# Causal masks as sixteen 32x32 identity blocks, and x transposed ahead of the values' weighing

### What is the reference?

```python
scores = jnp.einsum('bnlh,bnph->bnlp', qm, km) / np.sqrt(HEAD_DIM)
scores = jnp.where(mask, scores, MASK_FILL)
attn = jax.nn.softmax(scores, axis=-1)
out = jnp.einsum('bnlp,bnph->bnlh', attn, vm)
return out @ Wo.T + bo
```

### What does the change do?

A constant of 128 x 512 in bf16 (`above_diagonal`) takes the place of the triangle of 128 x 128. Its 32 rows of group r hold, for each quarter q of the queries, -1e30 where a key comes after the query. `mask_later_keys` fills a bank by four matmuls, each with one 32x32 block of the identity as weights, on row group r and column group q of the array, and 512 columns moving. Bank g takes row group g in l1a and (0, 2, 1, 3)[g] in l2a. In l2a all masks of a block now stand ahead of the scores of both halves. In `softmax_attention`, `transpose_x(i + 2)` moves from behind `transpose_p(i - 1, 1)` to ahead of `weigh_values(i - 2)`. The programs of ScalarE and VectorE are not changed.

```diff
-        step.sig(nc.gpsimd.memset(G.neg_upper[:, :], 0.0))
+        step.sig(nc.gpsimd.memset(G.above[:, :], 0.0))
...
-        step.sig(nc.gpsimd.affine_select(out=G.neg_upper[:, :], in_=G.neg_upper[:, :], compare_op=ALU.is_ge,
-                                         fill=-1e30, base=0, pattern=[[-1, P]], channel_multiplier=1))
...
         step.do(nc.gpsimd.tensor_copy(G.identb[:, :], G.ident[:, :]))
+        for r in range(4):
+            above = G.above[32 * r:32 * r + 32, :]
+            step.do(nc.gpsimd.affine_select(out=above, in_=above, compare_op=ALU.is_ge, fill=-1e30, base=0, pattern=[[32, 4], [-1, P]],
+                                            channel_multiplier=1))
...
                 else:
-                    nc.tensor.matmul(bank, G.identb[:, :], G.neg_upper[:, :].unsqueeze(1).to_broadcast([P, 4, P]),
-                                     start=True, stop=False)
+                    mask_later_keys(nc, G, bank, r)
...
             if mid:
                 transpose_p(i - 1, 0)
+            if new:
+                transpose_x(i + 2)
             if old:
                 weigh_values(i - 2)
             if mid:
                 transpose_p(i - 1, 1)
             if new:
-                transpose_x(i + 2)
                 project_q(i + 2)
...
+def mask_later_keys(nc, G, bank, r):
+
+    rows = slice(32 * r, 32 * r + 32)
+    for q in range(4):
+        nc.tensor.matmul(bank[32 * q:32 * q + 32, :], G.identb[rows, rows], G.above[rows, q * P:(q + 1) * P].unsqueeze(1).to_broadcast([32, 4, P]),
+                         start=True, stop=False)
...
         def scores(b):
             q = qk[b // 2 % 2]
             for u in range(2):
+                past(pe, (pt0_ready, pt1_ready)[u], b)
+                for g in (2 * u, 2 * u + 1):
+                    mask_later_keys(nc, G, psS[:, g * 512:(g + 1) * 512], (0, 2, 1, 3)[g])
+            for u in range(2):
                 pe.wait_ge(c_even, b // 2 * 4 + 2 * (u + 1))
                 pe.wait_ge(c_odd, b // 2 * 4 + 2 * (u + 1))
-                past(pe, (pt0_ready, pt1_ready)[u], b)
-                for g in (2 * u, 2 * u + 1):
-                    nc.tensor.matmul(psS[:, g * 512:(g + 1) * 512], G.identb[:, :],
-                                     G.neg_upper[:, :].unsqueeze(1).to_broadcast([P, 4, P]), start=True, stop=False)
                 for h in range(8 * u, 8 * u + 8):
...
-        G.triu, G.neg_upper = sb("triu", [P, P]), sb("neg_upper", [P, P], BF16)
+        G.triu, G.above = sb("triu", [P, P]), sb("above_diagonal", [P, 4 * P], BF16)
```

### What does the profiler show before the change?

One profiled execution on the slowest core, in us unless ns is written; L12 is line 12 of the kernel. 1 busy time (PEld: TensorE's weight loads), 2 busy tenths in 40 slices (PEclk: granted clock), 3 DMA queues, 4 the chain that ended last, 5 costly groups with the idle time before them and its releaser, 6 DMA issues. The chain is left out here.

```text
span 2493.0 us, 48623 instructions
## 1 busy us (share of the span) xinstructions
PE 2221.8 (89%) x17358; PEld 1814.4 (73%) x17360; DVE 1680.9 (67%) x3260; ACT 1318.5 (53%) x3083; POOL 805.3 (32%) x1019
## 2 busy tenths in 40 slices
PE   6979799999699797989999979999779897999875
PEld 5857587887476696778888658888567686788652
DVE  4767544774666586765677646666677785888858
ACT  4558635665477663542666443333476574445335
POOL 4656402333255442100233202222211100544365
PEclk9989879999899898979999999999889999999888
DMA  3000082113400000032211430000200002877711
GB/s 113 2 1 2 1 338 83 52 52 131 147 2 2 22 2 1 2 157 115 100 52 51 163 130 1 2 1 1 102 1 1 1 1 88 229 207 214 230 29 34
DMA packets 102933, 178.37 MB, mean 72 GB/s; under 512 B 59687, under 2 KB 71591, under 8 KB 97578
## 3 DMA queue, kind: packets, MB, share of 16 engines
q1 hardware_dynamic: 85514, 135.93, 16.4%
q0 software_dynamic: 9792, 28.85, 3.6%
q10 hardware_dynamic: 7392, 10.49, 1.2%
HBM read 112.44 MB, written 62.78 MB: 70 GB/s over the span
## 5 line engine op out<-in xcount | busy, mean ns | idle before, releaser
L2356 POOL TENSOR_TENSOR l2a_Pn<-l2a_Pn,l2a_rden 128x1024 f32<-128x1024 f32 x32 | 60.0, 1897 | 288.9 <-DVE l2a_rden L2595 288.9
L1630 ACT ACTIVATE l0f_w_parts<-l0f_W 128x512 fp32r (+1 forms) x117 | 90.4, 775 | 64.8 <-PE l0f_psG L1435 50.4
L1788 DVE TENSOR_TENSOR l0f_w_parts<-l0f_W,l0f_w_parts 128x512 fp32r<-128x512 f32 (+1 forms) x117 | 99.2, 867 | 37.7 <-ACT l0f_w_parts L1630 37.5
L1630 ACT ACTIVATE l1f_w_parts<-l1f_W 128x512 fp32r (+1 forms) x117 | 90.5, 774 | 63.1 <-PE l1f_psG L1435 50.3
L4188 POOL TENSOR_TENSOR l3x_Pn<-l3x_Pn,l3x_fac 128x616 f32<-128x616 f32 (+2 forms) x96 | 70.3, 761 | 150.3 <-DVE l3x_fac L4267 140.6
L1788 DVE TENSOR_TENSOR l1f_w_parts<-l1f_W,l1f_w_parts 128x512 fp32r<-128x512 f32 (+1 forms) x117 | 99.2, 867 | 12.6 <-ACT l1f_w_parts L1630 12.2
L1488 PE MATMUL l1f_psY<-l1f_W,l1f_XT_hT 128*128 (+1 forms) x440 | 104.2, 380 | 0.8 <-ACT l1f_XT_hT L1610 0.8
L883 ACT ACTIVATE l1a_att_Pn<-l1a_att_psS,l1a_att_nmx 128x128 f32<-128x128 f32 x256 | 91.8, 418 | 1.7 <-DVE l1a_att_nmx L1002 1.7
L883 ACT ACTIVATE l0x_Pn<-l0x_psS,l0x_nmx 128x128 f32<-128x128 f32 x256 | 91.7, 418 | 0.9 <-DVE l0x_nmx L1002 0.9
L706 POOL TENSOR_TENSOR l1a_att_Pn<-l1a_att_Pn,l1a_att_rden 128x512 f32<-128x512 f32 x64 | 66.5, 1039 | 72.1 <-DVE l1a_att_rden L1009 72.1
L1488 PEld LDWEIGHTS l1f_psY<-l1f_W,l1f_XT_hT 128*128 128x128 f32 x440 | 80.3, 190 | 10.8 <-issue 1.0
(11 more groups left out here) (883 smaller groups left out, 7652.5 us busy)
## 6 DMA issues: line engine op xcount, KB each, us to landing
relative_rows<-l3x_ext SPq DMA_DIRECT2D x32, 516.0 KB, 5.9
l1f_W<-in_l1f_w SPq DMA_DIRECT2D x9, 1536.0 KB, 20.1
l0f_W<-in_l0f_w SPq DMA_DIRECT2D x8, 1536.0 KB, 26.4
cumulative_rows<-l3x_cum SPq DMA_DIRECT2D x32, 384.0 KB, 3.4
l3x_K<-keys SPq DMA_DIRECT2D x16, 512.0 KB, 5.2
l3x_rel<-relative_rows SPq DMA_DIRECT2D x32, 231.0 KB
values<-l1f_W SPq DMA_DIRECT2D x11, 512.0 KB, 5.6
l3x_V<-values SPq DMA_DIRECT2D x16, 308.0 KB
```

The source lines that it names most:

```text
L1630: nc.scalar.activation(w_high[i], W[:, bass.ds(act_offsets[k] + o, m)], ACT.Copy).then_inc(high_ready, 1)
L1788: nc.vector.tensor_tensor(w_low[i], W[:, bass.ds(dve_offsets[k] + o, m)], w_high[i], ALU.subtract).then_inc(low_ready, 1)
L2356: nc.gpsimd.tensor_tensor(part, part, rden[b % 2][:, 8 * u:8 * u + 8].unsqueeze(2).to_broadcast([P, 8, P]), ALU.mult)\
```

### What were the times without the change?

| what | value |
|---|---|
| executions | 2498.01, 2488.06, 2493.70 us |
| median | 2493.7 us |
| span of the profiled execution | 2493.0 us |
| TensorE busy (PE) | 2221.8 us, 89% |
| VectorE busy (DVE) | 1680.9 us, 67% |
| ScalarE busy (ACT) | 1318.5 us, 53% |
| GpSimd busy (POOL) | 805.3 us, 32% |
| l0x, 152 to 289 us: PE busy, granted clock | 123.0 of 137 us, 0.97 |
| l1a, 664 to 810 us: PE busy, granted clock | 132.3 of 146 us, 0.99 |
| l2a, 1478 to 1766 us: PE busy, granted clock | 280.5 of 288 us, 1.00 |

### What did the forecast say?

The prediction took TensorE to bound the kernel where the change acts. From 2493.7 us it subtracted 9 (l1a masks) and 9.5 (l2a masks), with 0 for transpose and set-up, giving about 2475 us, between 2465 and 2488.

### Did it help?

Run time went down by 0.5%.

| | before | after |
|---|---|---|
| median of 5 executions | 2492.27 us (2488.06 to 2498.01) | 2481.43 us (2478.89 to 2483.89) |
| ratio | | 0.995, 95% interval 0.9935 to 0.9964 |
| span of the profiled execution | 2493.0 us | 2477.2 us |
| TensorE busy | 2221.8 us | 2197.7 us |
| steady block of l0x | 8.99 us | 9.01 us |

The kernel became 10.8 us faster (2492.27 - 2481.43). A block is timed from the start of its masks to the start of the next block's, and its figure is the median over a stage's blocks (in l2a of seven even and seven odd ones, counted from 0). The stretches from first to last block shrank by 6.7 us in l1a and by 5.1 us in l2a, 11.8 us together, which is the measured gain within its interval. The two profiled executions lie 15.8 us apart; the rest of that lies outside these two stretches, most of it in stages whose code is the same.

What follows compares the result with a forecast made beforehand.

Steps and rivals of the forecast that it cites:

- Sixteen pieces overlap: Masks in l1a and l2a: sixteen 32x32 pieces cost between 0.24 and 0.54 us, taken as 0.40.
- The rival: Masks: pieces run one by one at 0.24 us, 3.8 us a block, kernel 2584 us; slower by over 0.5% given 0.04.
- l1a: 9 us forecast: Masks in l1a: 0.96 us a block becomes 0.40, saving 0.56 us a block, 9 us in 16 blocks.
- l2a: 9.5 us forecast: Masks in l2a: two pairs, 1.06 us a block, become 0.40, saving 0.66 us a block, about 9.5 us in all.
- a reserve for the last two blocks alone: l2a saves only about 9.5 us, since its last two blocks have no projections to hide other waits behind.
- The earlier transpose: 0 forecast: l0x and l1a: TensorE's 0.54 us wait for ScalarE's copy of transposed x stays; worth about 0.
- The set-up: The wider mask constant is built during set-up, behind VectorE's statistics, and costs 0.

### Why was the prediction right on the whole, and which terms were off?

The change was forecast to bring the kernel to 2475 us, between 2465 and 2488, with 0.65 on faster by over half a per cent. It takes 2481.4 us, 10.8 us less than before (ratio 0.995, interval 0.9935 to 0.9964). The direction and the range held; the gain came out at 0.6 of the forecast 18.5 us. Whether it is more than half a per cent is not decided: the two medians differ by 0.43%, and the interval reaches from 0.36% to 0.65%.

**The main cause.** TensorE puts the causal masks down faster: sixteen 32x32 pieces on sixteen different parts of the array take 0.36 us a block in l1a where four 128x128 masks took 0.96, and 0.37 us in l2a where two pairs took 1.06. With the new masks alone and x transposed at its old place the kernel took 2481.7 us, the time of the whole change; with x transposed earlier and the old masks it took 2495.0 us against 2493.0, ratio 1.0007 with an interval of 0.9991 to 1.0022.

**Sixteen pieces overlap.** The forecast put them between 0.24 us (all side by side) and 0.54 us (one by one at the weighing's pace of 0.034 us a record) and took 0.40, the figure of l0x's four masks on row parts. They took 0.36, of which 0.31 lie behind the start of the last piece. That 0.40 came so near is in part luck: it is the duration of l0x's group, and from its start to the start of the scores that group takes 0.22 us (223.10 to 223.32); the pieces pay about 0.1 us on top for a change of the array's division, which the forecast left out. The rival, pieces that run one after the other at 0.24 us and cost 3.8 us a block, did not come. The Trainium skill, "TensorEngine Tiling (Array Packing)", section Theoretical Speedup, gives up to 16 times where both dimensions are small; here sixteen pieces of 512 columns took the time of 1.5 of the full masks at 0.24 us each, a factor of about 11 (16 times 0.24, divided by 0.36).

**l1a: 9 us forecast, 6.7 measured.** The forecast let each of sixteen blocks shrink by what the masks save. They save 0.60 us, but the block shrank by 0.48, from 9.74 to 9.26, and the third block not at all (9.94 us before, 9.96 after). Most of the difference between 0.60 and 0.48 stands just ahead of the masks: from the start of the output's projection to the first mask it took 0.86 us, to the first piece 0.96. A drain of TensorE between the full array and the divided one would look like this. Single matmuls show the same price in three places: where one matmul follows another on the same division of the array it starts 0.21 us later, and 0.31 us later from the full array to the pieces, from the pieces to the scores on row parts, and, before the change, from the full masks to those scores. So the old masks cost one such change ahead of the scores and the new ones two. l0x agrees, where masks on four row parts have always followed the same projection, and the stretch was 0.97 us before the change (222.13 to 223.10). The Trainium skill, "TensorEngine Tiling (Array Packing)", section Key Properties, says that changing the tiling mode drains TensorE; the 0.10 us in both stages agrees with that. No run changed the division alone: that the 0.10 us goes with the change of division is read from these rows, and that it is a drain is only argued.

**l2a: 9.5 us forecast, 5.1 measured.** This is the step that was mis-sized most. It treated TensorE as the bound of the whole block, with a reserve for the last two blocks alone. The masks and scores in fact got shorter by more than forecast, 0.91 us a block instead of 0.66: the masks by 0.69, and the scores by 0.22 (from 2.20 to 1.98 us), since both halves' masks now stand together and two changes of the array's division between the halves are gone. No run had the pieces without this new order, so the split between the two is read from the trace. But the even blocks shrank by 0.57 us and the odd ones by 0.16. The projections of q and k, which follow, need the banks that ScalarE and VectorE copy out, and those copies stand behind the softmax in the programs of both engines. The last of these waits, in odd and even blocks alike, is for VectorE's copy, which comes behind two maxima, two subtractions and two sums: it now ends 0.05 us ahead of the projection that needs its bank, where it ended 0.31 us ahead in an odd block before. With the old masks this chain just kept up, and the projections ran in 5.76 us; now TensorE comes to them earlier than the chain lets it go, and they take 6.07 us in even blocks and 6.52 in odd ones. In odd blocks the chain begins 0.43 us later than it could, because VectorE normalises the next pair of blocks (0.64 us) between the end of one block and the maxima of the next. With that normalising moved into a gap of VectorE the odd blocks fell from 19.27 to 18.85 us, as expected of that run (the kernel took 2475.6 us, with 12 us between single executions); the same move with the old masks left them at 19.43 us (ratio 0.9995, interval 0.9983 to 1.0008). So the lost part of the gain in odd blocks is shown by a run. That the 0.31 us still lost in every block is the wait for VectorE's copy is read from the trace alone; no run shortened that chain in the even blocks.

**The earlier transpose: 0 forecast, 0 measured.** The wait of 0.54 us ahead of q's projection, in l0x and l1a alike, names ScalarE's copy of the transposed x as its releaser. That copy had no idle time ahead of it; it came in its turn behind four exponentials and a copy of transposed P, for which ScalarE had waited 2.32 us for TensorE. Feeding it sooner only lets the transposed x lie longer in PSUM: with the change it was there by 727.75 us and was taken at 729.43. The wait stayed at 0.55 us, and with the transpose moved alone the blocks took 9.74 and 8.99 us, as before.

**The set-up.** The wider constant was forecast to cost nothing; the first matmul of the program starts at 16.2 us instead of 16.1.

### What carries over to other kernels?

A wait that names a copy as its releaser is not cured by feeding the copy earlier when the copying engine was busy up to its start: look for idle time ahead of the releaser, and if there is none, that engine's order is what remains to be changed (here no run tried that). When TensorE's part of a block gets shorter, the gain is bounded by how far every chain that meets it later in the block can follow; l2a's projections ran without a stop in 5.76 us, and yet of 0.91 us its blocks could keep only 0.57 (even) or 0.16 (odd). A mask or another constant term with a blockwise structure is cheap on the divided array: sixteen pieces for the time of one and a half. Count the changes of the array's division along with the pieces: l1a's masks added one a block, and the new order of l2a's took two away.

### What did the runs show of the hardware that was not expected?

Sixteen 32x32 pieces that use row parts and column parts at once hardly queue: in l1a all sixteen had started within 0.05 us (six of them within the first 0.02), far denser than the 0.034 us a record that the weighing on four column parts shows, and the scores started 0.36 us after the first piece. Changing the division of the array showed a price of about 0.1 us each time: 0.31 us from the start of one matmul to the start of the next where 0.21 was the pace without a change. In l2a, where the weighing ahead of the masks already uses 64-column parts, such a change stood ahead of the old masks as it does ahead of the pieces, and the stretch from the weighing to the masks stayed at 2.10 us (1591.57 to 1593.67 before, 1577.57 to 1579.67 after).
